# Linear attention with routed experts: first stage and attention slots reordered, scales shared out anew between GpSimd and VectorE

## The edit

GpSimd normalises 11 of the 32 tiles instead of 8. The values of batches 2 and 3 and the keys of batch 2 come earlier in the first stage, and ScalarE's order follows. VectorE makes all four parts of the lane comparison in one run; the queries of batches 0 and 1 are projected ahead of the matmuls that make the token list; some KV masks and the code that finds each step's expert (`places`, `experts`, `words`, the old `staircase`) move into the first attention slots. The numerators wait for the masks that they need instead of all. GpSimd scales 14 tiles instead of 20, VectorE 18 instead of 12. The wide tiles are the last 9 instead of 12, and 25 gathers instead of 27 go ahead of the first scatter.

```diff
--- before.py
+++ after.py
@@ -37,7 +37,8 @@
     TC = 12
     XG = 4
     TG = 4
-    XN_POOL = 1
+    XN_POOL = (1, 1, 1, 2, 2, 1, 1, 2)
+    V_FIRST = 4
     CHOOSE = (0, 16, 24, 32)
     V_BY_DVE = (11, 13, 15)
     WORDS_AT = 10
@@ -46,7 +47,7 @@
     LAG = 1
     V_BANKS = 3
     K_BANKS = 4
-    K_EARLY = 2
+    K_EARLY = 3
     WAKING = 16
     TOKENS_AT = 10
     VALUES_FIRST = 12
@@ -57,8 +58,10 @@
     TH = NT // PARTS
     PER_WORD = 3
     SCALE_LAG = 2
-    EARLY = 20
-    UNSCATTERED = 27
+    EARLY = 23
+    POOL_SCALES = 14
+    UNSCATTERED = 25
+    SCALED = 20
     LOOK = 3
     ZT_RING = 3
     FFN_AT = NB
@@ -159,7 +162,7 @@
         heads = sb("heads", [P, 2, TB, D])
         headsT = sb("headsT", [P, 2, TB * P])
 
-        scaled = sb("scaled", [P, EARLY, D])
+        scaled = sb("scaled", [P, SCALED, D])
         rowsT = xn
         zT = sb("zT", [P, ZT_RING, P])
         hT = sb("hT", [P, 2, F])
@@ -186,7 +189,7 @@
         route, max_ready, sig_exp, chosen_ready, meta_ready = (
             sem(n) for n in ("route", "max_ready", "sig_exp", "chosen_ready", "meta_ready"))
         ranks_done, tok_done, index_ready, expert_ready = (sem(n) for n in ("ranks_done", "tok_done", "index_ready", "expert_ready"))
-        lane_ready, tile_val_ready, own_ready = sem("lane_ready"), sem("tile_val_ready"), sem("own_ready")
+        lane_ready, tile_val_ready, past_ready, own_ready = (sem(n) for n in ("lane_ready", "tile_val_ready", "past_ready", "own_ready"))
 
         v_done, v_copied, v_by_dve = sem("v_done"), sem("v_copied"), sem("v_by_dve")
         k_done, k_neg_ready, k_pos_ready, k_exp_ready, k_summed, kv_done, kv_ready = (
@@ -246,7 +249,7 @@
 
         def num_bank(b):
 
-            return bank[4 if b % 2 else 7]
+            return bank[{1: 0}.get(b, 4 if b % 2 else 7)]
 
         def out_bank(b):
 
@@ -381,7 +384,7 @@
             def normalise(gr):
 
                 pool.wait_ge(rstd_ready, chunk_of(gr * TG) + 1)
-                for t in range((gr + 1) * TG - XN_POOL, (gr + 1) * TG):
+                for t in range((gr + 1) * TG - XN_POOL[gr], (gr + 1) * TG):
                     last = g.tensor_scalar(xn[:, t, 0:D], x[:, t, :], mean[:, t:t + 1], rstd[:, t:t + 1], ALU.subtract, ALU.mult)
                 last.then_inc(xn_by_pool, 1)
 
@@ -451,7 +454,7 @@
                     pool.wait_ge(zx_out, 16 * TB * STORES)
                     pool.wait_ge(zb_out, 16 * TB * PIECES)
                 gather(t)
-                if SCALE_LAG <= t < EARLY + SCALE_LAG:
+                if SCALE_LAG <= t < POOL_SCALES + SCALE_LAG:
                     scale(t - SCALE_LAG)
             pool.wait_ge(base_out, 16 * PIECES)
             for t in range(NT):
@@ -516,20 +519,22 @@
             sqrt_of(1)
             copy_v(0)
             copy_v(1)
-            for b in range(K_EARLY):
-                signs_of_k(b)
+            signs_of_k(0)
+            signs_of_k(1)
+            for b in range(TB, V_FIRST):
+                copy_v(b)
             for gr in range(2, NG + LAG):
                 if gr < NG:
                     copy_xnT(gr)
+                if gr == 2:
+                    sqrt_of(2)
+                    sqrt_of_second()
                 for j in range(TG // TB):
                     b = (gr - LAG) * TG // TB + j
                     if b == NB - 2:
                         a.activation(warm[:, :], mean[:, 0:1], ACT.Exp, scale=0.0)
-                    if b not in V_BY_DVE:
+                    if b >= V_FIRST and b not in V_BY_DVE:
                         copy_v(b)
-                    if b == 2:
-                        sqrt_of(2)
-                        sqrt_of_second()
 
             def exp_of_k(b):
 
@@ -537,11 +542,11 @@
                 act.wait_ge(k_neg_ready, b + 1)
                 a.activation(k_exp[:, part, :], k_neg[:, b % 2, :], ACT.Exp, scale=-1.0).then_inc(k_exp_ready, 1)
 
-            for b in range(K_EARLY):
-                exp_of_k(b)
+            exp_of_k(0)
+            exp_of_k(1)
             act.wait_ge(max_ready, len(CHOOSE) - 1)
             a.activation(alpha_e[:, :], aff_max[:, :], ACT.Exp, scale=-1.0).then_inc(sig_exp, 1)
-            for b in range(K_EARLY, NB):
+            for b in range(2, NB):
                 signs_of_k(b)
                 exp_of_k(b)
 
@@ -628,7 +633,7 @@
                 last.then_inc(v_done, 1)
 
             def project_k(b):
-                pe.wait_ge(xnT_ready, 1 if b < K_EARLY else NG)
+                pe.wait_ge(xnT_ready, TB * b // TG + 1 if b < K_EARLY else NG)
                 if b >= K_EARLY + K_BANKS:
                     pe.wait_ge(k_exp_ready, b - K_BANKS + 1)
                 if k_bank(b) in (v_bank(NB - 3), v_bank(NB - 2)) and b < K_EARLY + K_BANKS:
@@ -643,18 +648,22 @@
                 if gr == LAG:
                     pe.wait_ge(cent_wv_in, 16 * 2)
                 for b in range((gr - LAG) * TG // TB, (gr - LAG + 1) * TG // TB):
-                    if b >= 0:
+                    if 0 <= b < TB or b >= V_FIRST:
                         values(b)
                 if gr == LAG:
                     pe.wait_ge(attw_in, 16 * 3)
-                    for b in range(K_EARLY):
-                        project_k(b)
+                    project_k(0)
+                    project_k(1)
+                    for b in range(TB, V_FIRST):
+                        values(b)
+                    project_k(2)
             for b in range((NG - LAG) * TG // TB, NB):
                 values(b)
 
             def ranks():
 
                 pe.wait_ge(const_ready, 6)
+                pe.wait_ge(k_pos_ready, K_EARLY)
                 pe.wait_ge(chosen_ready, 1)
                 hot = chosen[:, :, :].rearrange("p e t -> p (e t)")
                 t_.matmul(bank[RANKS][:, 0:E * NT], before[:, :], hot, start=True, stop=True)
@@ -694,8 +703,10 @@
                 if b == 0:
                     pe.wait_ge(kv_ready, KV_PER_BANK)
                     pe.wait_ge(index_ready, 1)
+                elif num_bank(b) is bank[KV[-1]]:
+                    pe.wait_ge(kv_ready, NB)
                 else:
-                    pe.wait_ge(kv_ready, NB)
+                    pe.wait_ge(kv_ready, min((b // KV_PER_BANK + 1) * KV_PER_BANK, NB))
                 wait_for(pe, heads_ready, b - 1)
                 for j in range(TB):
                     mm = t_.matmul(num_bank(b)[:, j * KVW:(j + 1) * KVW], feat_q[:, par, j * P:(j + 1) * P], kv_all[:, b, :],
@@ -704,6 +715,8 @@
 
             def turn_heads(b, par):
                 pe.wait_ge(heads_ready, b + 1)
+                if b == 0:
+                    pe.wait_ge(kv_ready, (KV.index(HT, 1) + 1) * KV_PER_BANK)
                 wait_for(pe, ht_copied, b)
                 for j in range(TB):
                     mm = t_.transpose(bank[HT][:, j * P:(j + 1) * P], heads[:, par, j, :], ident[:, :])
@@ -712,6 +725,8 @@
             def out_project(b, par):
                 pe.wait_ge(ht_copied, b + 1)
                 wait_for(pe, base_ready, b - 1)
+                if b == 0:
+                    pe.wait_ge(kv_ready, (len(KV) - 1) * KV_PER_BANK)
                 if b == NB - 2:
                     pe.wait_ge(heads_ready, NB)
                 for j in range(TB):
@@ -720,12 +735,12 @@
                 mm.then_inc(att_done, 1)
 
             def turn_rows(t):
-                if t < EARLY:
+                if t < POOL_SCALES:
                     pe.wait_ge(scaled_ready, t + 1)
                 else:
-                    pe.wait_ge(scaled_late, t - EARLY + 1)
+                    pe.wait_ge(scaled_late, t - POOL_SCALES + 1)
                 wait_for(pe, rowsT_ready, t)
-                t_.transpose(bank[ZT][:, 0:P], scaled[:, t % EARLY, :], ident[:, :]).then_inc(turn_done, 1)
+                t_.transpose(bank[ZT][:, 0:P], scaled[:, t % SCALED, :], ident[:, :]).then_inc(turn_done, 1)
 
             def hidden(s, par):
                 pe.wait_ge(zt_ready, s + 1)
@@ -760,11 +775,11 @@
                     ranks()
             for b in range(TOKENS_AT + 1 + K_BANKS, NB):
                 project_k(b)
-            tokens()
             for b in range(TOKENS_AT + 1, VALUES_FIRST):
                 keys_values(b)
             project_q(0)
             project_q(1)
+            tokens()
             for b in range(VALUES_FIRST, NB):
                 keys_values(b)
             pe.wait_ge(w2_in, 16)
@@ -845,9 +860,9 @@
             def normalise(c):
 
                 for t in range(CHUNK[c], CHUNK[c + 1]):
-                    if t % TG < TG - XN_POOL:
+                    if t % TG < TG - XN_POOL[t // TG]:
                         ins = v_.tensor_scalar(xn[:, t, 0:D], x[:, t, :], mean[:, t:t + 1], rstd[:, t:t + 1], ALU.subtract, ALU.mult)
-                        if t % TG == TG - XN_POOL - 1:
+                        if t % TG == TG - XN_POOL[t // TG] - 1:
                             ins.then_inc(xn_by_dve, 1)
                         yield
 
@@ -872,10 +887,10 @@
             moments(1, seen, seen)
             rsqrts(1, seen)
```

(40 more changed lines are left out.)

## The program it belongs to

```python
def _L0_attn_ref(x, Wq, Wk, Wv, Wo):          # H = 16 heads of HD = 8
    q = _feature_map((x @ Wq.T).reshape(b, n, H, HD))     # elu(a) + 1
    k = _feature_map((x @ Wk.T).reshape(b, n, H, HD))
    v = (x @ Wv.T).reshape(b, n, H, HD)
    kv = jnp.einsum('bnhd,bnhm->bhdm', k, v)
    k_sum = k.sum(axis=1)
    numerator = jnp.einsum('bnhd,bhdm->bnhm', q, kv)
    denominator = jnp.einsum('bnhd,bhd->bnh', q, k_sum)[..., None]
    out = numerator / (denominator + EPS)
    return out.reshape(b, n, d) @ Wo.T

def _L0_ffn_ref(input_features, centroids, ln_g, ln_b, w1, b1, w2, b2):   # E = 8 experts, F = 512
    aff = x @ centroids.T
    assign = jnp.argmax(aff, axis=1)
    order = jnp.argsort(assign)
    xs = x[order]; es = assign[order]
    alpha = jax.nn.sigmoid(jnp.take_along_axis(aff[order], es[:, None], axis=1))
    for e in range(nE):
        h = _layernorm(xs, ln_g[e], ln_b[e])
        h = jax.nn.relu(h @ w1[e].T + b1[e])
        ye = xs + h @ w2[e].T + b2[e]
        y = y + jnp.where((es == e)[:, None], ye, 0.0)
    out_sorted = alpha * y + (1.0 - alpha) * xs
    return out_sorted[jnp.argsort(order)].reshape(Bf, Sf, Df)

x = x + _L0_attn_ref(xn, ...) + _L0_ffn_ref(xn, ...)      # xn = _layernorm(x)
```

## The kernel as it stood

| | before |
|---|---|
| time, median of 3 | 153.77 us (153.74 to 154.54) |
| profiled execution: its own time, its span | 153.62 us, 151.9 us |
| TensorE / VectorE / ScalarE / GpSimd busy | 91% / 73% / 67% / 77% |
| GpSimd in the chain that ended last | 25% of the span, all of it indirect DMAs but for their issue |
| 32 gathers, 20 scales on GpSimd | 20 x 1.013 and 12 x 0.991 us, 20 x 0.659 us |
| 20 adding scatters, 12 whole scatters | 20 x 1.591 us, 12 x 0.969 us |

### Profiler output for the unedited kernel

How to read it: one execution, slowest core, us unless ns; L and a number is a source line. 1 busy time by engine, 2 the same in 40 slices (tenths; PEclk the granted TensorE clock), 3 DMA queues, 4 the chain that set the end, 5 groups by cost and what they waited for, 6 DMA issues and landing times. The chain is left out here.

```text
span 151.9 us, 4737 instructions
## 1 busy us (share of the span) xinstructions
PE 138.2 (91%) x1138; PEld 132.5 (87%) x1138; DVE 111.0 (73%) x393; ACT 101.6 (67%) x334; POOL 117.6 (77%) x145
## 2 busy tenths in 40 slices
PE   3986898998999998999999999999999999999930
PEld 3975898997987997989999999999999999999920
DVE  2999998999989986896866554777677666656440
ACT  7636989998357786867466667666666665666600
POOL 7755466999587868888888778878888888877774
PEclk9999999999999999999999999999999999999995
DMA  4999200399974999888389988878878878641111
GB/s 131 352 290 428 121 4 2 132 343 302 263 141 114 300 303 331 243 191 216 104 244 277 348 240 216 205 186 199 201 176 175 170 169 179 117 52 44 51 52 52
DMA packets 26601, 29.10 MB, mean 192 GB/s; under 512 B 3024, under 2 KB 20432, under 8 KB 26448
## 3 DMA queue, kind: packets, MB, share of 16 engines
q1 hardware_dynamic: 21808, 23.69, 52.3%
q0 software_dynamic: 4480, 5.05, 17.8%
q10 hardware_dynamic: 288, 0.07, 0.2%
HBM read 18.18 MB, written 10.62 MB: 190 GB/s over the span
## 5 line engine op out<-in xcount | busy, mean ns | idle before, releaser
L571 ACT ACTIVATE hT<-bank,b 128x128 f32<-128x128 f32 x156 | 44.7, 368 | 25.5 <-PE bank L736 25.3
L748 PE MATMUL bank<-w,hT 128*128 x312 | 42.7, 280 | 1.0 <-ACT hT L571 0.7
L736 PE MATMUL bank<-zT,feat_k 128*128 128x128 f32 x312 | 41.2, 275 | 0.0
L748 PEld LDWEIGHTS bank<-w,hT 128*128 128x128 f32 x312 | 37.8, 191 | 2.2 <-issue 1.5
L736 PEld LDWEIGHTS bank<-zT,feat_k 128*128 128x128 f32 x312 | 37.9, 192 | 0.0
L408 POOL DMA_INDIRECT out<-rows,token_at x20 | 31.8, 1591 | 6.1 <-issue 5.8
L395 POOL DMA_INDIRECT rows<-z_rows,token_at x20 | 20.3, 1013 | 5.3 <-issue 3.5
L1059 DVE TENSOR_SCALAR zT<-xn,ln_g,ln_b 128x128 f32 x39 | 15.1, 387 | 9.6 <-issue 8.5
L1074 DVE SCALAR_TENSOR_TENSOR rows<-y_own,weight,rows 128x128 f32 x39 | 13.9, 357 | 7.9 <-DVE y_own L1066 6.0
L403 POOL TENSOR_SCALAR scaled<-rows 128x128 f32<-128x128 f32 x20 | 13.2, 659 | 2.8 <-DMA rows<-z_rows,token_at 2.3
L445 POOL TENSOR_TENSOR feat_k<-feat_k,k_exp 128x256 f32<-128x256 f32 x16 | 14.0, 898 | 1.7 <-ACT k_exp L538 1.1
(11 more groups left out here) (125 smaller groups left out, 259.1 us busy)
## 6 DMA issues: line engine op xcount, KB each, us to landing
feat_k<-in_w1T SPq DMA_DIRECT2D x39, 256.0 KB, 3.9
z_rows<-xn SPq DMA_DIRECT2D x4, 528.0 KB, 5.2
z_base_rows<-xn SPq DMA_DIRECT2D x8, 264.0 KB
x<-in_x SPq DMA_DIRECT2D x8, 256.0 KB, 4.4
w<-in_w2T SPq DMA_DIRECT2D x1, 2048.0 KB, 9.3
z_base_rows<-x SPq DMA_DIRECT2D x16, 128.0 KB
out<-x SPq DMA_DIRECT2D x8, 256.0 KB
b<-in_b SPq DMA_DIRECT2D x1, 512.0 KB, 4.4
```

The lines of the kernel that those rows point to most:

```text
L571: last = a.activation(hT[:, par, c * P:(c + 1) * P], bank[hidden_bank(s)][:, c * P:(c + 1) * P], ACT.Relu, bias=b1[:, c, bass.ds(e, 1)])
L736: last = t_.matmul(bank[hidden_bank(s)][:, c * P:(c + 1) * P], w1_now[:, s % W1_RING * FC + c, :], zT[:, s % ZT_RING, :], start=True, stop ...
L748: last = t_.matmul(bank[y_bank(s)][:, 0:D], hT[:, par, c * P:(c + 1) * P], w2[:, bass.ds(e * (FC * D) + c * D, D)], start=(c == 0), stop=( ...
```

## Measured

The kernel now needs 0.78% more time.

The change makes the kernel slower, by 0.8%: 154.86 us against 153.75, each the median of ten executions; the ratio is 1.0078 with a 95% interval of 1.0056 to 1.0100. The span of the profiled execution grows from 151.9 to 152.9 us.

The account below looks back on a forecast made before the run. GpSimd's scatters were taken to bound the end: 4.2 us added behind the first scatter, less 2.8 us from its earlier start, gave +1.4 us with the reordered stages at zero; forecast 155.2 us, range 152.7 to 156.8.

Parts of the forecast that it names:

- GpSimd's scatters set the end: At the kernel's end: GpSimd's scatters run back to back from 103 us on, with no wait for VectorE among them.
- only 2.8 of the 6 us: Ahead of the first scatter: six scales (3.5 us) and two gathers (2.5) go, but the scatter starts just 2.8 us earlier.
- The arrival itself: GpSimd reaching its first scatter, before any wait for the eighth expert result: claimed at 84.5 us instead of 90.53.
- Behind the first scatter 4.2 us are added: GpSimd's tail: two more gathers, 2.5 us, and three adding scatters in place of whole ones, 1.7 us.
- the 0.3 us of issue: Between the eighth result, put at 87.4 us, and GpSimd's first scatter: claimed to take 0.3 us.
- The reordered stages together give TensorE nothing: First stage and attention slots: perhaps 0.3 us gained, about as much lost, counted as zero together.
- The feared loss in the attention slots: Step comparison (0.93 us alone) and neighbours, moved where VectorE is nearly full, may push TensorE back by about 0.3 us.
- the forecast start of the first scatter: GpSimd's first scatter: eighth result at 87.4 us plus 0.3 of issue gives 87.7 us.
- The way to the other side: Rival, faster: TensorE gaps close (1.0, 0.5, first stage 0.8 us), eighth result 2.3 us earlier, 152.9 us; chance of faster 0.17.

## Afterwards

### Why the kernel became slower, and where the prediction was right and wrong

The main cause: the first scatter of GpSimd is held by the eighth expert result, and the change put more GpSimd work behind that point (two gathers, and three adding scatters in place of cheaper whole ones) and left the room in front of it empty. In the changed kernel GpSimd is free at 82.4 us, waits 5.14 us, starts its first scatter at 87.54 instead of 90.53, and then needs 63.5 us of indirect DMAs instead of 59.5. With the gathers ahead put back from 25 to 27, and nothing else, the changed kernel took 152.32 us instead of 154.86: below the 153.75 of the kernel before. With only the scales, the wide tiles and the gathers ahead changed, and the stages left as they were, it took 155.78 us. That the wait is for this result, and not for the attention's stores that the code awaits at the same place, is read from five kernels: the scatter starts 0.85 or 0.86 us after the result in each, but 12.2 to 12.6 us after the issue of the last store.

- *GpSimd's scatters set the end.* Right. With three wide tiles more in the changed kernel, each of which replaces an adding scatter at a pitch of 1.87 us by a whole one at about 1.27, the time fell to 153.00 us. The chain view of the kernel before does begin with a VectorE result at 102.95 us, but the scatter behind it stood idle only for its 0.30 us of issue. By the Trainium skill, "DMA: Bandwidth & Descriptors", section "SWDGE vs HWDGE vs iDMA", an accumulating DMA can be issued from GpSimd only. In this trace all 32 scatters stand on GpSimd; no run tried another engine.
- *GpSimd would now arrive before the eighth result, so that taking six scales and two gathers away buys only 2.8 of the 6 us.* Right in the mechanism and nearly in the sum: 2.99 us. The same two gathers moved in the kernel before, where GpSimd came 2.8 us after the result, left it at 153.86 us, no difference that can be measured. The arrival itself was put at 84.5 us and was 82.7 with the issue, since the token indices came 0.8 us earlier and a scale of 1.11 us and some waits for gathers fell away; as the wait swallows it, this cost nothing.
- *Behind the first scatter 4.2 us are added.* Right: 4.03. The adding scatters were slightly shorter than before (mean 1.577 against 1.591 us, 0.3 us over 20 of them).
- *From the end of the eighth result to the scatter it takes the 0.3 us of issue.* Wrong. It took 0.86 us (86.68 to 87.54), and 0.85 or 0.86 in four other kernels in which GpSimd stood waiting. The 0.3 is the gap between two indirect DMAs that wait for nothing else. The term was too small by 0.56 us.
- *The reordered stages together give TensorE nothing: 0.3 us from the first stage, and as much lost in the attention slots.* Wrong. The term that failed is this zero. It left out the stretch between the first stage and the attention, where TensorE had waited 0.46 us for a copy by VectorE and 0.65 for a sum by GpSimd; both waits went, and the stretch became 0.66 us shorter in every kernel with the new order. The feared loss in the attention slots did not show (25.30 to 25.54 us with the old order, 25.35 to 25.52 with the new, over four kernels each), though VectorE was busy there for 22.1 of 25.3 us before and 22.6 of 25.5 after. In the profiled pair the eighth result came 0.71 us earlier. The reorder alone took 153.00 us, 0.6% less than before. This 0.71 us and the missed 0.56 of the release have opposite signs, so it is luck that the forecast start of the first scatter, 87.7 us, lies so near the measured 87.54; the forecast time, 155.2 us against 154.86, owes its nearness to that in part.
- *The way to the other side was a gain of 2.3 us on TensorE.* Only a part of it came, the 0.66 us ahead of the attention. The way to a faster kernel was another one, two gathers more in front.

What stays open: with only the scales shared out anew the kernel before took 153.06 us, 0.65% less, but its profiled execution was the slowest of its ten, so which wait limits that kernel at the median is not shown. In that execution GpSimd stood idle 3.65 us before its first wide gather, probably for the attention's stores, and 1.0 to 1.1 us before two later ones for earlier gathers; in the reorder alone one such wait of 0.98 us stands. These waits are seen but not priced. Fewer wide tiles put the first wide gather later, and in the changed kernel it stood idle for 0.34 us only; what that is worth by itself no run separates.

### What to carry to other kernels

Work that an in-order engine can do ahead of a wait is free up to the moment at which the wait ends; count that room, the arrival against the release, before work is moved behind it, and count it again after each change that makes the engine arrive earlier. Here six scales taken off it made the engine about 3.5 us earlier (an estimate, 6 x 0.59 us), and that room should not have been met with fewer gathers ahead. A bundle of changes hides this: its two good parts, the reorder and the new split of the scales, gained 0.6% each alone; with 27 gathers ahead the whole bundle gained 1.0%, and with 25 it lost 0.8%.

### What the hardware showed beyond that

A waiting GpSimd starts an indirect DMA 0.86 us after the recorded end of the VectorE instruction that releases it, in five kernels alike (0.85 in one); a GpSimd that comes late to the same wait needs 0.30, as in the kernel before.

The comparison of the steps, one VectorE instruction on 128 x 273 numbers with two inputs, took 0.93 us in its old place and 0.45 in its new one; three further kernels with the old place show 0.91 to 0.92, three with the new one 0.44 to 0.45. In the old place (39.36 us) GpSimd was in its long run of two-input sums until 39.98 us, in the new one (45.38 us) it stood idle between a gather and the first scale:
```profile
37.38 2.60 POOL L445 TENSOR_TENSOR feat_k<-feat_k,k_exp 128x256 f32<-128x256 f32 x3
...
43.77 0.94 POOL L398 DMA_INDIRECT rows<-z_rows,token_at  x1 [0.30 <-issue]
45.89 0.60 POOL L406 TENSOR_SCALAR scaled<-rows 128x128 f32<-128x128 f32 x1 [1.17 <-DMA rows<-z_rows,token_at]
```
The first line is of the kernel before, the others of the changed one. By the Trainium skill, "SBUF — State Buffer", section "SBUF: two separate sides", the engine that comes second to the port pair shared by VectorE and GpSimd is blocked for the whole instruction of the other, and a VectorE instruction with two inputs from this memory is of that kind against a GpSimd one that reads it. The traces agree, 0.93 against 0.45 us, but no run took GpSimd's sums away and left the comparison in its place, so the cause is argued and not shown.
